# Attention A, its normalisations and the first gate/up block as one step table per engine, with the loads, the first down phase and the tables of attention B reordered

## The edit

The functions of attention A are replaced by one table per engine (`PE_A`, `POOL_A`, `ACT_A`, `DVE_A`) whose steps mix the two batches, the normalisations on either side and the first gate/up block (`gu`). The weighted sum of batch 1 has a bank of its own and the output tiles share two banks. TensorE's table also has 32 transposes of the identity matrix (`warm`), and ScalarE a small activation ahead of its first work. The loads of x and of the first weights are shared between two queues, and the three tables of attention B are loaded behind the first feed-forward weights. In the first down phase the steps of normalisation and of weight splitting for attention B are placed between the tiles. The shared list of first steps becomes one table per engine; GpSimd takes the low parts of the first unit's q; the zeroed half of `k1` goes, since the two key buffers become neighbours. The unit tables of attention B have another order. The diff is cut; the steps of `run_a` have the bodies of the functions that they replace.

```diff
@@ -242,8 +241,15 @@
                     sp.wait_ge(*w)
                 sp.dma_start(raw[:, slot, :], weights[piece]).then_inc(sem_, 16)
 
-            for s in range(A_PIECES):
-                load(s, s, s, ld_a[s])
+            x_t = x_in.rearrange("b (t p) c -> p (b t) c", p=P)
+            for t in (0, 2):
+                sp.dma_start(x[:, t, :], x_t[:, t, :]).then_inc(x_in_sem[t], 16)
+            load(0, 0, 0, ld_a[0])
+            load(2, 2, 2, ld_a[2])
+            for t in (5, 7):
+                sp.dma_start(x[:, t, :], x_t[:, t, :]).then_inc(x_in_sem[t], 16)
+            load(3, 3, 3, ld_a[3])
+            sp.dma_start(a_bo[:], bo).then_inc(small_in, 16)
...
                 chunk(0)
+                if n == 0:
+                    sp.dma_start(tab_q[:], rope_q).then_inc(table_in, 16)
+                    sp.dma_start(tab_k[:], rope_k).then_inc(table_in, 16)
+                    sp.dma_start(tab_m[:], masks).then_inc(table_in, 16)
...
                 if what == "w":
                     wanted = b == 1 and not group_last if 2 <= arg < 6 else \
-                        b == 0 and not (group_first if arg >= 6 else group_last)
+                        b == 0 and not (arg < 2 and group_last)
                     if not wanted:
...
         PE_UNIT = [
-            ("s", 0, (0, 0)), ("kv", 1, 0), ("pv", -1, (2, 2)), ("s", 0, (0, 1)), ("kv", 1, 1),
-            ("t", -1, (3, 0)), ("s", 0, (0, 2)), ("y", -1, 2), ("pv", -1, (3, 0)), ("t", -1, (3, 1)),
...
+            ("s", 0, (0, 0)), ("kv", 1, 0), ("s", 0, (0, 1)), ("pv", -1, (2, 2)), ("kv", 1, 1),
+            ("t", -1, (3, 0)), ("s", 0, (0, 2)), ("kv", 1, 2), ("y", -1, 2), ("t", -1, (3, 1)),
+            ("pv", -1, (3, 0)), ("s", 0, (0, 3)), ("pv", -1, (3, 1)), ("t", -1, (3, 2)), ("kv", 1, 3),
...
         ]
 
...
+        PE_FIRST = [
+            ("kv", 0, 0), ("q", 0, (0, 0)), ("ln", 0, ("t", 2, 5)), ("q", 0, (0, 1)), ("kv", 0, 1),
+            ("q", 0, (1, 0)), ("q", 0, (1, 1)), ("kv", 0, 2), ("ln", 0, ("t", 2, 6)), ("kv", 0, 3),
+            ("ln", 0, ("t", 2, 7)), ("q", 0, (2, 0)), ("q", 0, (2, 1)), ("q", 0, (3, 0)), ("kt", 0, 0),
+            ("q", 0, (3, 1)),
+        ]
...
             if n == 3:
                 return bank[1] if t < TB else bank[3 + t % 2]
+            if n == 1 and t < TB:
+                return bank[5]
             return bank[6 + t % 2]
 
...
         def a_y_bank(t):
 
-            return bank[[1, 2, 3, 0, 4, 5, 3, 2][t]]
+            return bank[2 + 2 * (t % 2)]
+
+        def a_pv_bank(b):
+
+            return bank[3 * b]
+
+        PE_A = [
+            ("warm", 0, 16), ("ln", 0, 0), ("ln", 0, 1), ("ln", 0, 2), ("warm", 0, 4), ("ln", 0, 3),
+            ("warm", 0, 4), ("qkv", 0, 0), ("qkv", 0, 1), ("warm", 0, 4), ("warm", 0, 4), ("ln", 0, 4),
+            ("ln", 0, 5), ("s", 0, 0), ("s", 0, 1), ("qkv", 0, 2), ("ln", 0, 6), ("ln", 0, 7), ("s", 0, 2),
+            ("v", 0, 0), ("s", 0, 3), ("qkv", 1, 0), ("qkv", 1, 1), ("t", 0, 0), ("t", 0, 1), ("qkv", 1, 2),
+            ("s", 1, 0), ("pv", 0, 0), ("s", 1, 1), ("t", 0, 2), ("pv", 0, 1), ("t", 0, 3), ("pv", 0, 2),
+            ("v", 1, 0), ("pv", 0, 3), ("s", 1, 2), ("s", 1, 3), ("y", 0, 0), ("y", 0, 1), ("t", 1, 0),
+            ("y", 0, 2), ("y", 0, 3), ("t", 1, 1), ("pv", 1, 0), ("ln", 1, 0), ("pv", 1, 1), ("t", 1, 2),
+            ("ln", 1, 1), ("t", 1, 3), ("pv", 1, 2), ("ln", 1, 2), ("pv", 1, 3), ("ln", 1, 3), ("y", 1, 0),
+            ("y", 1, 1), ("y", 1, 2), ("y", 1, 3), ("gu", 0, 0), ("ln", 1, 4), ("ln", 1, 5), ("ln", 1, 6),
+            ("ln", 1, 7), ("gu", 0, 1), ("gu", 1, 0), ("gu", 1, 1),
+        ]
+
...
+        ACT_A = [
+            ("aw", 0, 0), ("aw", 0, 1), ("ln", 0, 0), ("ln", 0, 1), ("ln", 0, 2), ("ln", 0, 3), ("qk", 0, 0),
+            ("qk", 0, 1), ("aw", 0, 2), ("ln", 0, 4), ("ln", 0, 5), ("s", 0, 0), ("s", 0, 1), ("ln", 0, 6),
...
+        DVE_A = [
+            ("bn", 0, 0), ("bn", 0, 1), ("var", 0, 0), ("var", 0, 1), ("center", 0, 0), ("bn", 0, 2),
+            ("bn", 0, 3), ("var", 0, 2), ("var", 0, 3), ("center", 0, 1), ("center", 0, 2), ("ln", 0, 0),
+            ("center", 0, 3), ("ln", 0, 1), ("ln", 0, 2), ("ln", 0, 3), ("bn", 0, 4), ("bn", 0, 5),
...
                 chunk(NI - 1, 0, last=True)
-                if n == 0:
-                    for j in range(6):
-                        run("w", 0, 0, j, None)
                 for t in range(NT):
                     signs(f_steps * n + NB * NI + t + 1, t % 2)
-                    if n == 0 and t:
-                        norm(2, [t - 1])
+                    if n == 0:
+                        if t:
+                            norm(2, [t - 1])
+                        if 0 < t < 7:
+                            run("w", 0, 0, t - 1, None)
...
@@ -543,13 +625,14 @@
         @block.scalar
         def _(act):
             x_t = x_in.rearrange("b (t p) c -> p (b t) c", p=P)
-            for t in range(NT):
+            for t in (1, 3):
+                act.dma_start(x[:, t, :], x_t[:, t, :]).then_inc(x_in_sem[t], 16)
+            act.dma_start(raw[:, 1, :], weights[1]).then_inc(ld_a[1], 16)
+            for t in (4, 6):
                 act.dma_start(x[:, t, :], x_t[:, t, :]).then_inc(x_in_sem[t], 16)
             act.dma_start(a_bias[:], bqkv).then_inc(small_in, 16)
-            act.dma_start(a_bo[:], bo).then_inc(small_in, 16)
-            act.dma_start(tab_q[:], rope_q).then_inc(table_in, 16)
-            act.dma_start(tab_k[:], rope_k).then_inc(table_in, 16)
-            act.dma_start(tab_m[:], masks).then_inc(table_in, 16)
+            act.wait_ge(ident_set, 2)
+            act.activation(idle[:], mhalf[:, :, 0], ACT.Copy)
 
...
-            norm(0, range(1))
-            for j in range(3):
-                split_hi(j, ld_a[j], 16, a_part(aw_hi, j))
-                norm(0, [j + 1])
-            split_hi(3, ld_a[3], 16, a_part(aw_hi, 3))
-            act.wait_ge(small_in, 32)
-            a_projected(0)
-            a_softmax(0)
-            a_projected(1)
-            a_weighted(0)
-            a_softmax(1)
-            gu_hi(0, 0, 0)
-            a_weighted(1)
...
+            for step in ACT_A:
+                run_a(*step)
...
-                if n == 0:
-
-                    act.wait_ge(f_up, NB * NI)
-                    for j in range(6):
-                        run("w", 0, 0, j, None)
                 for t in range(NT):
                     act.wait_ge(f_sgd, f_steps * n + NB * NI + t - 1)
                     act.wait_ge(f_y, NT * n + t + 1)
                     magnitude(t % 2, bank[4 + t % 2][:], 128.0)
-                    if n == 0 and t >= 3:
-                        norm(2, [t - 3])
+                    if n == 0:
+                        if t > 1:
+                            norm(2, [t - 2])
+                        if 0 < t < 7:
+                            run("w", 0, 0, t - 1, None)
 
...
-                for t in range(NT + 1):
-                    if n == 0 and 2 <= t:
-                        ln_center(2, t - 2)
-                    if n == 0 and 4 <= t:
-                        ln_rest(2, t - 4)
-                    if t < NT:
-                        truncate(f_steps * n + NB * NI + t + 1, t % 2)
-                    if t:
-                        add(t - 1)
-                        if n == 0:
-                            ln_stats(2, t - 1)
+                for t in range(NT):
+                    truncate(f_steps * n + NB * NI + t + 1, t % 2)
+                    if n == 0 and t > 1:
+                        ln_rest(2, t - 2)
+                    if n == 0 and t:
+                        ln_stats(2, t - 1)
+                    add(t)
+                    if n == 0 and t:
+                        ln_center(2, t - 1)
...
             dve.wait_ge(f_y, NT)
-            for w in (k1_hi, k1_lo):
-                for b in range(NB):
-                    dve.memset(w[:, b, P:2 * P].bitcast(F32), 0.0).then_inc(k1_zero, 1)
-            walk(dve, run, DVE_UNIT)
+            walk(dve, run, DVE_FIRST, DVE_UNIT)
             ln_stats(3, NT - 1)
...
+            def gate_up(b, j, i, par, out_ap, signal):
                 cols = slice(SEQ * b, SEQ * b + SEQ)
+                product(out_ap, [(wgu_hi[:, par, j, c, :], wgu_lo[:, par, j, c, :], xn_hi[:, c, cols],
+                                  xn_lo[:, c, cols]) for c in range(CK)]).then_inc(signal, 1)
+
+            def run_a(what, b, t):
...
+                elif what == "t":
+                    pe.wait_ge(a_norm, TB * b + TB)
+                    pe.wait_ge(ln_lo, NT)
+                    need(pe, a_ptl, j - 1)
...
+                elif what == "pv":
+                    pe.wait_ge(a_pth, j + 1)
+                    if t == 0:
+
+                        pe.wait_ge(a_v, b + 1)
+                        pe.wait_ge(*((a_v, NB) if b else (a_lo, 3)))
...
+                elif what == "y":
+                    pe.wait_ge(a_oh, b + 1)
+                    pe.wait_ge(lo_done, A_PIECES)
+
+                    if j < 2:
```

(259 more changed lines are left out.)

198 lines of the change are left out of this document (51 added, 147 removed), and 88 rows, old and new, of tables (ACT_A, ACT_UNIT, DVE_A, DVE_FIRST).

## The computation

```python
x = x + attn_a(layernorm(x), Wqkv, bqkv, Wo, bo)      # softmax(q k^T / sqrt(128)) v, then Wo, + bo
x = x + ffn(layernorm(x), w_gate, w_up, w_down)       # silu(gate) * up, truncated to int8, down, truncated
x = x + attn_b(layernorm(x), wq, wk, wv, wo)
x = x + ffn(layernorm(x), w_gate, w_up, w_down)
```

## Where the time went without the edit

| what | value |
|---|---|
| time, median of 3 runs | 1231.83 us (1231.51 to 1233.43) |
| profiled execution, its own time | 1229.36 us |
| profiled execution, span | 1227.6 us |
| TensorE matmul busy | 1174.3 us (96%) |
| TensorE weight load busy | 966.9 us (79%) |
| VectorE busy | 833.5 us (68%) |
| ScalarE busy | 652.2 us (53%) |
| GpSimd busy | 453.6 us (37%) |
| chain of waits, share of TensorE | 85% |

### One profiled run, no edit

The page is one execution under the profiler, slowest core; times in us unless marked ns, Lnnn a source line. Parts: engine busy times, 40 slices in busy tenths (PEclk is TensorE's granted clock), DMA queues, the critical chain, the costliest instruction groups (busy, mean ns, idle before and its releaser), DMA issues.

```text
span 1227.6 us, 19381 instructions
## 1 busy us (share of the span) xinstructions
PE 1174.3 (96%) x5976; PEld 966.9 (79%) x5976; DVE 833.5 (68%) x2055; ACT 652.2 (53%) x1490; POOL 453.6 (37%) x366
## 2 busy tenths in 40 slices
PE   5879999988999999999999999999999999999997
PEld 4658888876888888888888788888888876788886
DVE  6577665886676676766766666767667677676654
ACT  3634433225666665765756665666566667443421
POOL 6115444552423522622532442343342340244423
PEclk9989999998999999999999999999999999999999
DMA  5002212110100200110110110110020010022101
GB/s 210 7 11 78 77 60 61 34 35 1 47 6 10 69 9 1 51 34 0 50 36 0 43 43 0 34 51 0 26 59 1 10 52 1 27 77 66 46 9 60
DMA packets 24666, 45.76 MB, mean 37 GB/s; under 512 B 2864, under 2 KB 2864, under 8 KB 24624
## 3 DMA queue, kind: packets, MB, share of 16 engines
q1 hardware_dynamic: 22752, 41.43, 11.1%
q10 hardware_dynamic: 1872, 3.80, 0.8%
HBM read 43.12 MB, written 2.10 MB: 37 GB/s over the span
## 4 chain that ended last, share of the span: by engine, by line
PE 85%; DVE 6%; ACT 5%; POOL 2%; issue 2%; DMA 1%; POOLq 0%; ACTq 0%; DVEq 0%
PE bank L1077 17%; PE bank L1078 17%; PE bank L1079 17%; PE bank L1085 16%; PE bank L1088 9%; PE bank L1311 6%; PE bank L1226 1%; PE bank L1224 1%; ACT prob L715 1%; POOL f_val L467 1%; PE bank L1097 1%; DVE xn_tmp L778 1%; ACT qT_hi L705 1%; DVE f_off L886 1%; PE bank L1286 1%
## 5 line engine op out<-in xcount | busy, mean ns | idle before, releaser
L512 POOL TENSOR_TENSOR rq_cos<-rq_cos,rq_sin 128x512 f32<-128x512 f32 x64 | 84.1, 1314 | 286.8 <-DVE rq_sin L1005 286.3
L1039 DVE TENSOR_TENSOR pt_lo<-bank,pt_hi 128x512 fp32r<-128x512 f32 x160 | 110.2, 689 | 108.2 <-ACT pt_hi L724 106.7
L667 ACT ACTIVATE prob<-prob,rec 128x128 f32<-128x128 f32 (+3 forms) x256 | 142.2, 556 | 41.5 <-DVE rec L1055 39.7
L715 ACT ACTIVATE prob<-prob,nmax 128x128 f32<-128x128 f32 (+3 forms) x256 | 142.4, 556 | 39.3 <-DVE nmax L1031 38.7
L724 ACT ACTIVATE pt_hi<-bank 128x512 fp32r<-128x512 f32 x160 | 95.0, 594 | 113.9 <-PE bank L1311 113.8
L467 POOL TENSOR_TENSOR f_val<-f_val,f_sgn 128x512 f32<-128x512 f32 x60 | 83.0, 1384 | 180.3 <-DVE f_val L891 180.3
L1077 PE MATMUL bank<-xn_hi,wgu_lo 128*128 128x512 f32 x352 | 140.7, 400 | 3.0 <-DVE xn_lo L784 2.9
L1079 PE MATMUL bank<-xn_hi,wgu_hi 128*128 128x512 f32 x352 | 140.0, 398 | 0.0
L1078 PE MATMUL bank<-xn_lo,wgu_hi 128*128 128x512 f32 x352 | 140.0, 398 | 0.0
L518 POOL TENSOR_TENSOR qT_lo<-rq_cos,qT_hi 128x512 fp32r<-128x512 f32 x60 | 77.4, 1289 | 104.4 <-ACT qT_hi L705 104.4
L1031 DVE CUSTOM_DVE_ANT_0 prob<-bank,tab_m 128x256 f32<-128x256 f32 (+2 forms) x192 | 104.1, 542 | 0.0
(11 more groups left out here) (149 smaller groups left out, 2994.9 us busy)
## 6 DMA issues: line engine op xcount, KB each, us to landing
raw<-weights SPq DMA_DIRECT2D x150, 256.0 KB, 2.7
x<-x ACTq DMA_DIRECT2D x8, 256.0 KB, 6.2
out<-x SPq DMA_DIRECT2D x8, 256.0 KB, 2.0
tab_q<-rope_q ACTq DMA_DIRECT2D x1, 512.0 KB, 7.2
tab_k<-rope_k ACTq DMA_DIRECT2D x1, 512.0 KB, 8.0
tab_m<-masks ACTq DMA_DIRECT2D x1, 384.0 KB, 8.6
a_bo<-bo ACTq DMA_DIRECT2D x1, 256.0 KB, 6.4
a_bias<-bqkv ACTq DMA_DIRECT2D x1, 1.5 KB, 6.4
```

The source lines that it names most:

```text
L667: act.activation(prob[k % 2][:, h, 0:w], prob[k % 2][:, h, 0:w], ACT.Copy, scale=rec[:, k, h:h + 1]).then_inc(norm_done, 1)
L715: act.activation(prob[k % 2][:, h, 0:w], prob[k % 2][:, h, 0:w], ACT.Exp, bias=nmax[:, k, h:h + 1], scale=-1.0, accum_out=esum[:, k, h:h + ...
L1039: dve.tensor_tensor(pt_lo[:, par, :], bank[5 + par][:], pt_hi[:, par, :].bitcast(F32), ALU.subtract).then_inc(ptl_done, 1)
```

## Measured

Run time went down by 2.7%.

The changed kernel takes 1199.55 us (median of four runs, 1198.79 to 1199.68) where the kernel before takes 1232.63 us beside it: ratio 0.973, 95% interval 0.9713 to 0.9747, or 33 us faster. The forecast was 1210 us, so the time lies inside the range (1197 to 1225 us), but two of the three terms of the sum were wrong in size.

The account below looks back on a forecast made before the run. The prediction took TensorE to bound the kernel almost everywhere. It summed 1231.8 - 14 (start) - 7.5 (behind the first down phase), with nothing for the unit tables, to 1210.3 us, and predicted 1210 us, between 1197 and 1225 us.

Parts of the forecast that it names:

- the three terms of the sum: Gains counted: 14 us in the first 100 us, 7.5 us behind the first down phase, nothing for the new unit tables.
- TensorE bounds the kernel, and the change pays where it stands idle or slow: Whole kernel: TensorE bounds it almost everywhere, so gains come only where TensorE idles or runs below its clock.
- The start gives 14 us: First 100 us: of 27.7 us idle or slow, 7.3 us of waiting stays, some 20 are left, 14 us counted.
- First down phase and first unit give half of 15 us, 7.5: Behind the first down phase: 8.0 us idle of 50 plus 7.0 us of clock; half recovered, 7.5 us.
- The new unit tables give nothing: Unit tables of attention B: only 4.4 us of idle time in 600 us, so no gain counted.
- the window of 600 us: Profile stretch used to judge the new unit tables; TensorE idle for only 4.4 us in it.
- The sum: Whole kernel: 1231.8 - 14 - 7.5 = 1210.3 us.
- A bad unit order could cost 40 us: Units, repeated 14 to 16 times: a new 3 us stall in each costs over 40 us, ending about 1252 us; slower overall: 0.09.
- The 32 added transposes fall into idle time: Start of the kernel: the 32 added transposes fall into TensorE's idle start; no cost was counted.

## Afterwards

### Why the prediction was right in direction and too small

The main cause of the measured 33 us is the new order of the four unit tables of attention B. Put alone into the kernel before, it takes 15.2 us off (1215.31 against 1230.5 us; ratio 0.9876, 0.986 to 0.9893); with it alone undone the changed kernel goes from 1199.55 back to 1216.68 us. The new tables of attention A with the loads, put alone into the kernel before, take 9.3 us off (1221.25 against 1230.5 us; 0.9923, 0.9906 to 0.9939). The new down phase, first steps and key buffers are the difference between that kernel and the one with the unit tables undone: 4.6 us by the medians, some 6 us by the ratios. The forecast had nothing, 14 us and 7.5 us for these three. Together they give 29 to 31 us of the 33; the rest is not assigned.

- **TensorE bounds the kernel, and the change pays where it stands idle or slow: right.** Its idle time fell from 53.3 to 30.5 us, and to 36.5 us where the added transposes, which count as busy, are left out; around the first unit the granted clock rose from 0.86 to 1.00 (250 to 300 us).
- **The start gives 14 us: too much.** It gave 9.3, and 14 lies outside the interval (7.5 to 11.6 us). The gain came where the forecast looked for it, but less of the idle time could be used. In the first 100 us the matmul idle time fell from 24.3 to 13.0 us, and only to 18.9 us without the added transposes. VectorE executes its steps in order and remains what TensorE waits for: in the changed kernel TensorE waits 5.9 us for normalised tiles in that stretch. And the clock was counted as recovered with the idle time, which it was not: between 40 and 100 us the granted clock stood at half for 6.8 us before (70.7 to 77.5 us) and for 6.8 us after (55.8 to 59.2 and 72.9 to 76.3 us). In the profiled execution of the new start alone it did not fall there. The window from 0 to 40 us, 1.00 before and 0.91 after, can't be compared: until 19.4 us the products of the kernel before start 0.43 us apart, as they do where the granted clock reads 0.50 (75 to 77 us), though it reads 1.00.
- **First down phase and first unit give half of 15 us, 7.5: somewhat too much.** From the first down matmul to unit 2 the two traces differ by 9.2 us (1.7 in the down phase, 0.5 up to the second unit's products, 7.0 behind them). But 3.1 us of the last come with the unit tables alone. Without these tables the gain is 6.0 us by the traces (1.7, 0.5 and 3.8), beside the 4.6 to 6 us by the times. The granted clock did a part of it: between the start of unit 1 and that of unit 2 the granted clock stood at half for 10.2 us before (278.9 to 285.7 and 296.0 to 299.4 us), and not at all after.
- **The new unit tables give nothing: this step failed.** They gave 15.2 us. Two things were misread. First, the window of 600 us was taken for the tables' whole reach; the first unit (3.1 us) and the last turn (4.3 us) lay outside it. Secondly, the 4.4 us of idle time in it were taken for all that could be lost. One unit showed a wait of 0.34 us before the transposes, but the two starts stood 0.74 us apart where products follow each other after 0.23 us, so it lost 0.51. A matmul counts as busy for 0.40 us although its successor may start after 0.23, and so the first 0.17 us of a delay hide in busy time. The unit became 0.6 us shorter, 0.51 of it by this loss, and thirteen units make 7.8 us.
- **The sum: partly luck.** The 4.7 us too many for the start took back a part of what the unit tables gave beyond the forecast, but the forecast was still some 10 us too high.
- **A bad unit order could cost 40 us: the danger was real.** With TensorE's table alone in the kernel before, the unit took 50.0 to 50.3 us and the kernel 1254.2 us, 22 us more.
- **The 32 added transposes fall into idle time: no run speaks against it.** Without them the kernel takes 1200.5 us, not distinguishable from 1199.55, and TensorE shows some 6 us more idle time in the first 100 us. What they gain is not shown: the first products start 0.43 us apart without them and 0.23 in the changed kernel, but also 0.43 in the kernel with the unit tables undone, which has them.

How the unit's half microsecond went was followed by putting parts of the new order into the kernel before. With one step of ScalarE moved, the one that TensorE waited for, the time did not change (ratio 0.9997, 0.9985 to 1.0008): the wait of 0.3 us became one of 0.6 us for VectorE's low part, which stood behind three rotary products of 0.69 us each. In the kernel before TensorE was already 0.20 us late there, all of it hidden in busy time, so the delay at this place grew by what the other lost (0.71 us in all before, 0.75 after). TensorE's and ScalarE's tables together took both waits away in every second unit (48.0 us) and made a wait of 1.4 us for GpSimd's output weights in the others (49.6 us), no change in time (0.9996). With GpSimd's table too the kernel was 0.6% faster (0.9937), and only with VectorE's 1.2% (0.9876). TensorE's table alone lost 22 us; the other three were not timed alone. So the whole gain needed all four, and one wait stood right behind the other, on another engine.

The Trainium skill says on the page "PSUM — Partial Sum Buffer", in the section "Engine vs sequencer instructions", that the queues of ScalarE, VectorE and GpSimd are strictly first in, first out, and that matmuls start in program order. For VectorE the trace agrees: with ScalarE's step moved, the low part that TensorE waited for began at 644.92 us, as the last of the three rotary products ahead of it ended (644.88 us), and not when its input was there (643.32 us).

Not settled: how the 4.6 to 6 us divide among the down phase, the first steps and the key buffers, and where the last 3 to 4 us of the 33 come from. Those are of the size by which the start differs from one execution to another.

### What to carry to other kernels

Where an engine seems 99% busy, look at the distance between starts before and after its waits and compare it with the usual one, and multiply by the repeats: a shown wait of 0.34 us was a loss of 0.51 us, and a delay of 0.20 us showed no wait at all. Work that is added to fill a wait counts as busy, so a fall in idle time is no gain by itself: 24.3 us became 13.0 with the transposes and 18.9 without, in times that can't be told apart. A wait taken away is a gain only if the next one behind it, here on a third engine, has slack; when orders of several in-order engines depend on each other, test them one at a time to learn the chain, and change them together. When a window is used as a bound, check that it covers all that the change touches, first and last passes too.

### What the hardware showed

The granted clock at the start varied between profiled executions with the same first stages: it fell to half twice between 55 and 77 us in the changed kernel, twice between 58 and 79 us with the unit tables undone, and not at all there with the new start alone; without the transposes it fell once (57.0 to 60.4 us). The first products ran 0.23 us apart in the first and the third of these and 0.43 in the other two. The first down matmul moved between 193.6 and 199.0 us. In the kernels with the old start it moved between 204.3 and 208.7 us. A gain of a few microseconds at the start can't be read from one trace.
